# Two token shifts with the first half-rows read in place and only the second half-rows moved

## What was changed

`x` and `xa` become rows of three half-rows: slot 1 the first half, slot 0 the second half, slot 2 the second half of the token before. A plain row is read as slots 1 and 0 (a backward step over the slots), a shifted row as slots 1 and 2, which lie together. `xs` and `ms` are gone, and so are their copies of first halves and the transfer of zeros; slot 2 of the first token of each sequence is cleared once. The MLP's transfers wait for the normalisation of two pairs ago instead of the last pair and signal on two alternating semaphores. In the second layer the MLP writes its sum to the contiguous `x1`, from which the store reads, and the bias add is one instruction for each row block instead of one for two. The lists of steps stay as they are.

```diff
-        x = sb("x", [P, NBLK, D])
+        x3 = sb("x3", [P, NBLK, 3, DH])
+        x = x3[:, :, 1::-1, :]
-        xa = sb("xa", [P, NBLK, D])
-        xs = sb("xs", [P, BLKS, D])
+        xa3 = sb("xa3", [P, NBLK, 3, DH])
+        xa = xa3[:, :, 1::-1, :]
+        x_shifted = x3[:, :, 1:3, :].rearrange("p r a d -> p r (a d)")
+        xa_shifted = xa3[:, :, 1:3, :].rearrange("p r a d -> p r (a d)")
...
-                sp.dma_start(xs[:, b, 0:DH], x[:, r, 0:DH]).then_inc(xs_in[b], 16)
-                sp.dma_start(xs[1:P, b, DH:D], x[0:P - 1, r, DH:D]).then_inc(xs_in[b], 16)
+                sp.dma_start(x3[1:P, r, 2, :], x3[0:P - 1, r, 0, :]).then_inc(xs_in[b], 16)
                 if b:
-                    sp.dma_start(xs[0:1, b, DH:D], x[P - 1:P, r - 1, DH:D]).then_inc(xs_in[b], 16)
+                    sp.dma_start(x3[0:1, r, 2, :], x3[P - 1:P, r - 1, 0, :]).then_inc(xs_in[b], 16)
...
             def mlp_in(j, l, r):
                 need(sp, wo_added, (j + 1) * CB)
-                need(sp, m_norm, j)
-                sp.dma_start(ms[:, :, 0:DH], xa[:, r:r + CB, 0:DH]).then_inc(ms_in, 16)
-                sp.dma_start(ms[1:P, :, DH:D], xa[0:P - 1, r:r + CB, DH:D]).then_inc(ms_in, 16)
-                first = r % BLKS == 0
-                if first:
-                    sp.dma_start(ms[0:1, 1:CB, DH:D], xa[P - 1:P, r:r + CB - 1, DH:D]).then_inc(ms_in, 16)
-                    sp.dma_start(ms[0:1, 0, DH:D], T["zeros"]).then_inc(ms_in, 16)
-                else:
-                    sp.dma_start(ms[0:1, :, DH:D], xa[P - 1:P, r - 1:r + CB - 1, DH:D]).then_inc(ms_in, 16)
+                need(sp, m_norm, j - 1)
+                first = r + 1 if r % BLKS == 0 else r
+                sp.dma_start(xa3[1:P, r:r + CB, 2, :], xa3[0:P - 1, r:r + CB, 0, :]).then_inc(ms_in[j % 2], 16)
+                sp.dma_start(xa3[0:1, first:r + CB, 2, :], xa3[P - 1:P, first - 1:r + CB - 1, 0, :]).then_inc(ms_in[j % 2], 16)
...
+        def shifted(eng, j):
+
+            need(eng, ms_in[j % 2], 16 * 2 * (j // 2 + 1))
...
-                nc.tensor.transpose(p_small[:, 0:P], xs[:, b, :], ident[:, :]).then_inc(ht_mm, 1)
+                nc.tensor.transpose(p_small[:, 0:P], x_shifted[:, r, :], ident[:, :]).then_inc(ht_mm, 1)
...
-                    need(dve, ms_in, ms_count(min(r // CB + 1, MLPS // LAYERS - 1)))
-                nc.vector.tensor_tensor(xa[:, r, :], x[:, r, :], p_small[:, 0:D], ALU.add).then_inc(wo_added, 1)
+                    following = min(r // CB + 1, MLPS // LAYERS - 1)
+                    shifted(dve, following - 1)
+                    shifted(dve, following)
+                    need(dve, m_norm, r // CB + 1)
+                nc.vector.tensor_tensor(xa[:, r], x[:, r], halves(p_small[:, 0:D]), ALU.add).then_inc(wo_added, 1)
...
+            pool.memset(x3[0:1, 0::BLKS, 2, :], 0.0).then_inc(pad_done, 1)
+            pool.memset(xa3[0:1, 0::BLKS, 2, :], 0.0).then_inc(pad_done, 1)
...
-                    nc.gpsimd.tensor_tensor(x[:, rows, :], xa[:, rows, :], x1b[:, rows, :], ALU.add).then_inc(b2_added, 1)
+                    for i in range(r, r + CB):
+                        last = nc.gpsimd.tensor_tensor(halves(x1[:, i, :]), xa[:, i], halves(x1b[:, i, :]), ALU.add)
```

More of the change, by code:

```diff
@@ L146, in build_program @@
         OT = outs[:, 1].rearrange("p a (c t) -> p a c t", c=PAIRS)
-        ms = sb("ms", [P, CB, D])
         mst = sb("mst", [P, CB, 6])
@@ L195, in build_program @@
         vs_in = [sem(f"vs_in{b}") for b in range(BLKS)]
-        ms_in, out_done = sem("ms_in"), sem("out_done")
+        ms_in, out_done = [sem(f"ms_in{k}") for k in range(2)], sem("out_done")
         ht_mm, ht_hi, ht_copied = sem("ht_mm"), sem("ht_hi"), sem("ht_copied")
@@ L208, in build_program @@
         N_INIT = 3
-        N_PAD = 4
+        N_PAD = 5
         def need(eng, semaphore, count):
@@ L214, in need, with halves @@
                 eng.wait_ge(semaphore, count)
+        def halves(row):
+            return row.rearrange("p (a d) -> p a d", a=2)
         def run_slot(t, order, steps):
@@ L305, in store @@
                     need(sp, mlp_added, j + 1)
-                    sp.dma_start(out_d[:, r:r + CB, :], x[:, r:r + CB, :]).then_inc(out_done, 16)
+                    sp.dma_start(out_d[:, r:r + CB, :], x1[:, r:r + CB, :]).then_inc(out_done, 16)
             steps = {"shift_in": shift_in, "shift_v": shift_v, "mlp_in": mlp_in, "store": store}
@@ L311, in _ @@
             sp.wait_ge(out_done, 16 * (MLPS // LAYERS))
-        def ms_count(j):
-            per_seq = BLKS // CB
-            return 16 * (3 * (j + 1) + j // per_seq + 1)
+        def shifted(eng, j):
+            need(eng, ms_in[j % 2], 16 * 2 * (j // 2 + 1))
         @block.tensor
@@ L350, in transform_y @@
                     pe.wait_ge(wave_in, 16)
-                tokens = y[:, :, :].rearrange("p (s c a) d -> p c a s d", s=SEQS, c=SPANS)
+                tokens = y.rearrange("p (s c a) h d -> p c a s h d", s=SEQS, c=SPANS)
                 for f in range(FTILES):
@@ L424, in transpose_in @@
             def transpose_in(m, b, l, r):
-                need(pe, xs_in[b], 16 * (3 if b else 2) * (m // BLKS + 1))
+                need(pe, xs_in[b], 16 * (2 if b else 1) * (m // BLKS + 1))
                 small_read()
-                nc.tensor.transpose(p_small[:, 0:P], xs[:, b, :], ident[:, :]).then_inc(ht_mm, 1)
+                nc.tensor.transpose(p_small[:, 0:P], x_shifted[:, r, :], ident[:, :]).then_inc(ht_mm, 1)
             def project_qk(m, b, l, r):
@@ L950, in add_attention @@
                     need(dve, b2_added, r // CB + 1)
-                    need(dve, ms_in, ms_count(min(r // CB + 1, MLPS // LAYERS - 1)))
-                nc.vector.tensor_tensor(xa[:, r, :], x[:, r, :], p_small[:, 0:D], ALU.add).then_inc(wo_added, 1)
+                    following = min(r // CB + 1, MLPS // LAYERS - 1)
[3 more added lines that the diff above has]
+                nc.vector.tensor_tensor(xa[:, r], x[:, r], halves(p_small[:, 0:D]), ALU.add).then_inc(wo_added, 1)
             def mlp_stats(j, l, r):
-                need(dve, ms_in, ms_count(j))
+                shifted(dve, j)
                 for k in range(CB):
-                    nc.vector.bn_stats(mst[:, k, :], ms[:, k, :]).then_inc(m_stats, 1)
+                    nc.vector.bn_stats(mst[:, k, :], xa_shifted[:, r + k, :]).then_inc(m_stats, 1)
                 need(dve, m_stats, (2 * j + 1) * CB)
@@ L986, in mlp_add @@
                 need(dve, b2_added, j + 1)
-                xv = x[:, r:r + CB, :]
-                nc.vector.tensor_tensor(xv, xv, p_small[:, 0:CB * D].rearrange("p (k d) -> p k d", k=CB),
-                                        ALU.add).then_inc(mlp_added, 1)
+                if l == LAYERS - 1:
+                    total, ffn = x1[:, r:r + CB, :], p_small[:, 0:CB * D].rearrange("p (k d) -> p k d", k=CB)
+                else:
+                    total, ffn = x[:, r:r + CB], p_small[:, 0:CB * D].rearrange("p (k a d) -> p k a d", k=CB, a=2)
+                nc.vector.tensor_tensor(total, total, ffn, ALU.add).then_inc(mlp_added, 1)
             steps = {f.__name__: f for f in (
@@ L1025, in pair_norm @@
                     r = c * CB + n
-                    nc.gpsimd.tensor_scalar((y, x)[k][:, r, :], x1[:, r, :], ln_rs[:, c, k, n:n + 1], ln_nm[:, c, k, n:n + 1],
+                    nc.gpsimd.tensor_scalar((y, x)[k][:, r], halves(x1[:, r, :]), ln_rs[:, c, k, n:n + 1], ln_nm[:, c, k, n:n + 1],
                                             ALU.mult, ALU.add).then_inc((y_done, z_done)[k], 1)
@@ L1031, in _ @@
                 pair_norm(i, 0)
-            pool.memset(xs[0:1, 0, DH:D], 0.0).then_inc(pad_done, 1)
+            pool.memset(x3[0:1, 0::BLKS, 2, :], 0.0).then_inc(pad_done, 1)
+            pool.memset(xa3[0:1, 0::BLKS, 2, :], 0.0).then_inc(pad_done, 1)
             pool.memset(Vs[0:DH, 0, :, :], 0.0).then_inc(pad_done, 1)
@@ L1102, in mlp_norm @@
                 for k in range(CB):
-                    last = nc.gpsimd.tensor_scalar(mln[:, k, :], ms[:, k, :], mrs[:, k:k + 1], mnm[:, k:k + 1], ALU.mult, ALU.add)
+                    last = nc.gpsimd.tensor_scalar(mln[:, k, :], xa_shifted[:, r + k, :], mrs[:, k:k + 1], mnm[:, k:k + 1], ALU.mult, ALU.add)
                 last.then_inc(m_norm, 1)
             def mlp_bias(j, l, r):
-                rows = slice(r, r + CB)
                 need(pool, wo_added, (j + 1) * CB)
-                following = j * CB + CB
-                if following % BLKS:
-                    need(pool, xs_in[following % BLKS], 16 * 3 * (following // BLKS + 1))
                 if l == LAYERS - 1:
                     need(pool, x1b_done, r + CB)
-                    nc.gpsimd.tensor_tensor(x[:, rows, :], xa[:, rows, :], x1b[:, rows, :], ALU.add).then_inc(b2_added, 1)
-                else:
-                    nc.gpsimd.tensor_tensor(x[:, rows, :], xa[:, rows, :], b2[:, l, :].unsqueeze(1).broadcast_to([P, CB, D]),
```

(12 more changed lines are left out.)

## The computation

```python
def shift_token(t):
    t1, t2 = jnp.split(t, 2, axis=-1)
    t2 = jnp.pad(t2, ((0, 0), (1, 0), (0, 0)))[:, :-1]
    return jnp.concatenate([t1, t2], axis=-1)

def _layer(x, wqkv, qs, ksc, wo, lg, lb, w1, b1, w2, b2):
    h = shift_token(x)
    q, k, v = jnp.split(h @ wqkv, 3, axis=-1)
    ...
    x = x + o @ wo                      # o: local attention, 8 heads, windows of 64
    h = shift_token(x)
    mu = h.mean(-1, keepdims=True)
    var = h.var(-1, keepdims=True)
    h = (h - mu) / jnp.sqrt(var + 1e-05) * lg + lb
    h = h @ w1 + b1
    a, g = jnp.split(h, 2, axis=-1)
    h = a * jax.nn.gelu(g, approximate=False)
    x = x + h @ w2 + b2
    return x
```

## Baseline

| what | before |
|---|---|
| time, median of 3 runs (lowest to highest) | 306.77 us (305.85 to 311.38) |
| the profiled execution, time | 307.46 us |
| its span, slowest core (all cores) | 305.7 us (301.8 to 305.7) |
| busy, share of the span: TensorE, VectorE, ScalarE, GpSimd | 74%, 63%, 52%, 51% |
| TensorE busy in 110-130, 150-170, 250-270, 270-290, 290-306 us | 17.4, 19.0, 16.2, 10.4, 7.8 us |
| granted clock of TensorE in the same stretches | 1.00, 0.90, 1.00, 0.76, 0.50 |
| ScalarE waits for the transpose of the attention input | 35.7 us, 14 times |
| TensorE waits for the attention input's transfers | 7.0 us, 5 times |
| GpSimd, one 128x256 bias add / one 128x128 norm | 0.72 us / 0.45 us |

### Its profile

How to read it: one execution, slowest core, us unless ns; L and a number is a source line. 1 busy time by engine, 2 the same in 40 slices (tenths; PEclk the granted TensorE clock), 3 DMA queues, 4 the chain that set the end, 5 groups by cost and what they waited for, 6 DMA issues and landing times. The chain is left out here.

```text
span 305.7 us, 5918 instructions; the slowest of 8 cores (301.8 to 305.7 us)
## 1 busy us (share of the span) xinstructions
PE 225.9 (74%) x2058; PEld 182.9 (60%) x2058; DVE 191.7 (63%) x408; ACT 158.0 (52%) x339; POOL 155.1 (51%) x148
## 2 busy tenths in 40 slices
PE   6728472865779888997799599859977997849255
PEld 2527361643568676776677478748756776748144
DVE  3885988984577777765666457576737765433121
ACT  2085006126574668676566558665865668724010
POOL 3228427589755767644936493655448463020020
PEclk9766796697787999999699969998997999986755
DMA  4990000003201002002100300130011021000100
GB/s 110 317 309 21 0 2 17 0 0 75 50 23 23 3 16 64 2 18 53 37 2 21 69 0 2 37 70 2 9 43 39 1 72 36 13 23 2 34 0 17
DMA packets 17340, 12.51 MB, mean 41 GB/s; under 512 B 10486, under 2 KB 14496, under 8 KB 17312
## 3 DMA queue, kind: packets, MB, share of 16 engines
q1 hardware_dynamic: 17312, 12.14, 15.3%
HBM read 5.79 MB, written 0.52 MB: 21 GB/s over the span
## 5 line engine op out<-in xcount | busy, mean ns | idle before, releaser
L1090 POOL TENSOR_TENSOR rn<-ss,minus_half 128x16 f32<-128x16 f32 x16 | 46.6, 2910 | 17.2 <-DVE ss L914 16.5
L688 ACT ACTIVATE pS<-p_s,nbias,rn 128x128 f32<-128x128 f32 x128 | 46.3, 472 | 0.1
L1071 POOL TENSOR_TENSOR qk<-t 128x512 f32<-128x512 f32 x16 | 20.4, 1275 | 31.6 <-DVE t L893 31.6
L325 PE MATMUL p_qk<-wqkv,hT 128*128 128x512 f32 x96 | 29.2, 443 | 8.2 <-DVE hT L882 8.0
L499 PE MATMUL p_qk<-Vs,pT 128*64 128x65 f32 x256 | 21.9, 250 | 11.3 <-ACT sq L654 11.3
L1097 POOL TENSOR_TENSOR mrs<-mrs,minus_half 128x2 f32<-128x2 f32 x8 | 5.6, 702 | 47.1 <-DVE mrs L964 47.0
L499 PEld LDWEIGHTS p_qk<-Vs,pT 128*64 128x64 f32 x256 | 19.8, 163 | 14.8 <-issue 14.7
L918 DVE TENSOR_REDUCE nmax<-p_s 128x8 f32<-128x1024 f32 x16 | 19.6, 1225 | 13.0 <-PE p_s L479 13.0
L325 PEld LDWEIGHTS p_qk<-wqkv,hT 128*128 128x128 f32 x96 | 18.5, 207 | 14.9 <-DVE hT L882 11.5
L912 DVE TENSOR_REDUCE ss<-sq 128x16 f32<-128x1024 f32 x16 | 19.5, 1217 | 10.5 <-ACT sq L654 10.5
L889 DVE TENSOR_TENSOR t<-p_qk,tab 128x512 f32<-128x512 f32 x32 | 22.0, 687 | 4.8 <-PE p_qk L325 4.5
(11 more groups left out here) (115 smaller groups left out, 545.2 us busy)
## 6 DMA issues: line engine op xcount, KB each, us to landing
Vs<-V SPq DMA_DIRECT2D x28, 130.0 KB, 2.4
t<-in_wqkv_dram SPq DMA_DIRECT2D x1, 768.0 KB, 10.9
hidden<-in_wqkv_dram SPq DMA_DIRECT2D x1, 768.0 KB, 6.4
outs<-in_w_dram SPq DMA_DIRECT2D x2, 341.0 KB, 8.8
x<-in_x_dram SPq DMA_DIRECT2D x4, 128.0 KB, 5.2
wave<-in_wave_dram SPq DMA_DIRECT2D x1, 512.0 KB, 6.0
back<-in_back_dram SPq DMA_DIRECT2D x1, 512.0 KB, 6.6
tab<-in_rope_dram SPq DMA_DIRECT2D x1, 512.0 KB, 11.2
```

What stands on the lines that cost most here:

```text
L325: last = nc.tensor.matmul(out, weights(a), moving(b), start=(k == 0), stop=(k == 2))
L688: last = nc.scalar.activation(pS[:, m % 2, j, :], p_s[:, j * P:(j + 1) * P], ACT.Exp, bias=nbias[:, m % 2, j:j + 1], scale=rn[:, m % 2, h: ...
L1071: nc.gpsimd.tensor_tensor(qk[:, m % 2, 0:INNER], t1[:, m % 2, 0:INNER], t2[:, m % 2, 0:INNER], ALU.add).then_inc(q_added, 1)
L1090: nc.gpsimd.tensor_tensor(rn[:, m % 2, :], ss[:, m % 2, :], minus_half[:, :], ALU.pow).then_inc(rn_done, 1)
```

## Forecast, written ahead of the run

Bounds differ by stretch: TensorE 78% to 95% busy with fixed step orders in the middle, nothing overlapping at the end. Sum: 306.8 - 3.3 - 5.5 - 1.0 + 0.5 = 297.5, taken as 298.5 us, range 293 to 304.

## Measured

New time over old: 0.9666, so faster.

| what | before | after |
|---|---|---|
| time, median (lowest to highest) | 306.31 us (305.37 to 311.38) | 296.20 us (294.91 to 302.44) |
| ratio, 95% interval | 1 | 0.9666 (0.9611 to 0.9721) |
| span of the profiled execution (all cores) | 305.7 us (301.8 to 305.7) | 294.7 us (288.8 to 294.7) |
| TensorE, VectorE, ScalarE, GpSimd busy | 225.9, 191.7, 158.0, 155.1 us | 221.5, 191.7, 158.5, 156.4 us |

The kernel is 3.3% faster, 10 us. Ratios and intervals leave out executions in which one die ran at a lower clock; medians and ranges hold all of them, so where both are given the ratio is the better figure. The engines do the same work, and most of what went is idle time; TensorE's busy time fell by 4.4 us because its mean granted clock rose from 0.858 to 0.884. (Cores differ by some us; the timelines of before are of core 0, those of after of core 7, the slowest of each.)

The account below looks back on a forecast made before the run.

Parts of the forecast that it names:

- The copies and the zeros of the MLP input: MLP inputs need two transfers instead of three or four; 5.5 us gained in the first layers' and other waits, besides the end.
- the one-partition transfer was to become quick: Last transfer of each MLP shift: 2.78 us of issue, mostly waiting behind large copies' descriptors; another 1.9 us gained in last MLP.
- The end: Last MLP, where nothing overlaps: 0.7 us certain plus 1.9 us, perhaps 1 us more from TensorE's clock; 3.3 us in the sum.
- The attention shift: Shifted input of attention blocks: 0.54 us less issue in five places where TensorE waits, some 1 us in all.
- The relaxed wait: MLP input transfers: issue no longer waits for the previous pair's normalisation; no separate gain in the sum.
- The bias step in two instructions: GpSimd: two instructions of about 0.45 us instead of one of 0.72 us; 1.6 us, mostly hidden, priced at 0.5 us lost.
- the reversed half-row reads: Reading plain rows with their half-rows in reversed order was thought to cost nothing.
- The feared slowdown: Earlier arrivals mesh badly with fixed step orders, 0.5 us lost in each of 16 blocks: 314.8 us; slower by over 2%: 0.04.
- a last allowance: Whole kernel: forecast taken as 298.5 us instead of the summed 297.5, since some gain will turn into waits for TensorE.

## Looking back

### Why the forecast came out nearly right, and which of its steps did not

The forecast was 298.5 us and the kernel took 296.2 us (306.3 before, ratio 0.9666). The main cause was the one it named: a pair's MLP and a block's attention wait for a shifted input, and that input lands sooner when no copy of first halves is issued ahead of it. With all removed copies, the zeros and the tight wait put back, the kernel took 303.5 us, which is 7.5 of the 10.2 us. The rest, some 3 us, was chance: the buffer that the MLP's shift writes to came to begin at another address, which the forecast did not contain.

- **The copies and the zeros of the MLP input** were said to be worth 3.3 us in the last MLP and 5.5 us in the others, 8.8 us in all. Put back alone they cost about 6 us (301.9 to 302.1 us against 294.9 to 296.5). The mechanism was right and the size was not, for the reason in the next point.
- **The step that failed: the one-partition transfer was to become quick**, from 2.78 us of issue to 0.86, because I read its time as waiting behind the many descriptors (the single runs of 256 bytes that a transfer is cut into) of both big copies. It still took 2.8 to 2.9 us with one of them gone, so the 1.9 us said for it did not come. It waits behind the transfer over 127 partitions, which moves 63.5 KB at 18 GB/s with a mean busy share of 0.08 of the 16 DMA engines, while the removed one over 128 partitions moved 64 KB in some 0.6 us at up to 233 GB/s. With the 127 partitions moved as 112 and 15, the same one-partition transfer issued in 0.68 us and the kernel took 280.1 us. So descriptors were half seen rightly (the queue does block) and counted in the wrong place: not how many there are, but on how few DMA engines. The rule stands in the Trainium skill, DMA: Bandwidth & Descriptors, section "Why a DMA increments its semaphore by 16 and not by 1": a transfer issued from SyncE is spread over the largest number of engines, up to 16, that divides the slowest dimension of both its sides, so 127 partitions run on one. The trace agrees: 18 GB/s for 127 partitions, and bursts of 154 GB/s on one core and 191 on another for 112.
- **The end** gained 2.9 us of the 3.3 said (2.6 us for the data, the rest for the clock), by other parts. Data landed 1.1 us sooner, not 2.6, and some 0.5 us of this came of the start address: with that alone changed in the kernel before, the last statistics began 6.35 us after the first issue instead of 6.9. But the clock of TensorE gave 1.8 us on the slowest core: it stayed at 1.2 GHz to the end before, and rose to 2.4 GHz inside the last MLP after, so that the last 12 matmuls took 1.60 us instead of 2.93. On two of the 8 cores it did not rise after, and on one it rose before. Two errors that happened to cancel, which is luck.
- **The attention shift** was priced at 1 us, from the five places where TensorE was shown waiting for it, 7.0 us in all. That was misread: the count holds the same waits twice, once for the weight loads (3.8 us, 3 times) and once for the matmuls (3.2 us, 2 times), so there were three places. Its copy put back alone cost 3.7 us (ratio 0.9788 against 0.9666); on top of the MLP's copy, the zeros and the tight wait it cost some 1.5 us (7.5 - 6). The term was too small all the same. By the mean of the cores 2.3 us of the 3.7 lie between the first and the last MLP input and 0.7 us in the last MLP, where the clock rose on three cores instead of six. Waits of ScalarE and VectorE for what comes behind the shift may be what the price left out; no run shows it.
- **The relaxed wait**, one of the parts of the change, I gave nothing of its own; with the tight wait put back alone the kernel was no slower (ratio 0.9658 against 0.9666), though SyncE stood in it for 9.5 us, as it had for 9.9 us before. So what came behind must have had time.
- **The bias step in two instructions** was priced at 0.5 us. They take 0.456 us each against 0.72 us for the one. No run put the one instruction back. But the kernel with both copies, the zeros and the tight wait put back differs from the kernel before with only the start address changed by the layout, the two instructions, the contiguous sum and the semaphores, and the two took 303.5 and 302.8 us. So all of these together cost, net, no more than some 0.7 us, the reversed half-row reads, which were priced at nothing, among them.
- **Not in the forecast: where the buffer lies.** The staging buffer of the MLP began 32 bytes past a multiple of 256. With it gone the shift writes to rows that begin at 128 past one. The kernel before, with this start address alone changed, took 302.8 us (302.44 to 303.48), against 306.3 us, and 305.24 us at the lowest of all its executions. It fits the 2.8 us that stayed when the copies were back (ratio 0.991), with the same landing times: 6.3 to 6.5 us after the first issue instead of 6.9. The changed kernel was not run with its rows at the old address. A row distance of 192 values instead of 128 did not do it: landing stayed at 6.9 us, and the kernel was 1.1% slower (311.3 us), for a reason that stays open. What it is in the address (32 bytes against 64, 128 or 256) was not tried.
- **The feared slowdown**, that earlier arrivals mesh badly with the fixed step orders, did not come, not even with the input of the last pair landing 2.3 us sooner still (280.1 us).

The measured 296.2 us thus rests on about 7.5 us of the named mechanism, where 9.3 us had been forecast net of the bias step (8.3 us after a last allowance), and some 3 us of an unnamed one. That the two add up so near to the forecast is luck.

### What to carry to other kernels

Ask of each transfer how fast it moves and not only how long it takes to issue: one that crawls at 18 GB/s while its neighbours burst at 200 is the one to mend, and here a shift over 127 partitions moved as 112 and 15 was worth 16 us, more than the whole change. The attention shift still goes over 127 partitions in it. A wait of a queue is priced by what stands behind it, and a small transfer that issues slowly may only be next in line, as it was here. When a change moves or removes buffers, compare the start addresses too before all of its gain is put down to the idea. Look at every core before a change of the clock is put down to anything.

### What the runs showed of the hardware that I had not expected

- A transfer between partitions of 127 x 2 half-rows of 256 bytes moved at 18 GB/s, with a mean busy share of 0.08 of the 16 DMA engines; 128 x 2 of them reached 212 to 233 GB/s in a slice of 0.2 us. The next transfer of the same queue, of one or two half-rows, then took 2.8 to 2.9 us to issue, and 0.68 us behind 112 and 15 partitions.
- The same transfer into a buffer that began 32 bytes past a multiple of 256 moved at 15 to 17 GB/s in some of its last slices, where the other showed mostly 18 or 19, and landed about 0.5 us later than into one that began 128 bytes past it.
- TensorE's clock came back to 2.4 GHz within the last MLP on one core of 8 before, with 8.0 us of idle time ahead of it, on six after, with 6.7 to 6.9 us, and on six with the split transfer, with 4.4 us. The slowest core of the last stayed at 0.50 for its last 9 us. A shorter wait went with a quicker clock on most cores, but two of eight stayed low even so.
